# The tower's second layer in two alternating halves of 64 stationary rows, its bias added by VectorE

## What was changed

`hidden2` no longer has the bias matmul. Each of its four full-width matmuls (128 stationary columns, one per sample) becomes two with 64 each, which write the lower and upper 64 partitions of the result, in turn. The first of each half starts its accumulation. The bias row is loaded into all 128 partitions of a new table, as the third layer's weights already are. `finish` first adds this table to the result in a pass of its own, waits for that pass by a semaphore, and then runs the old pass on the sum. The row of ones, its memset and its semaphore go.

```diff
-        bt2_row_sb = sb("bt2_row_sb", [1, MLP2])
+        bt2_rows_sb = sb("bt2_rows_sb", [GROUP, MLP2])
...
-        ones_row = sb("ones_row", [1, GROUP])
+        biased = sb("biased", [GROUP, MLP2])
...
-            act.dma_start(bt2_row_sb[:], bt2_row).then_inc(mlp_in, 16)
+            act.dma_start(bt2_rows_sb[:], bt2_row.to_broadcast([GROUP, MLP2])).then_inc(mlp_in, 16)
...
                 dve.wait_ge(h2_done, g + 1)
-                nc.vector.scalar_tensor_tensor(weighed[:], h2_acc, 0.0, wt3_rows_sb[:], ALU.max, ALU.mult,
+                nc.vector.tensor_tensor(biased[:], h2_acc, bt2_rows_sb[:], ALU.add).then_inc(bias_added, 1)
+                dve.wait_ge(bias_added, g + 1)
+                nc.vector.scalar_tensor_tensor(weighed[:], biased[:], 0.0, wt3_rows_sb[:], ALU.max, ALU.mult,
                                                accum_out=scores_sb[:, bass.ds(g, 1)]).then_inc(mlp_free, 1)
...
-            nc.vector.memset(ones_row[:], 1.0).then_inc(ones_set, 1)
...
                 pe.wait_ge(h1_ready, MLP1 // P * (g + 1))
-                nc.tensor.matmul(h2_acc, ones_row[:], bt2_row_sb[:], start=True, stop=False)
                 for k in range(MLP1 // P):
-                    mm = nc.tensor.matmul(h2_acc, h1[:, k, :], wt2_sb[:, k, :], start=False,
-                                          stop=(k == MLP1 // P - 1))
+                    for a in range(2):
+                        some = slice(GROUP // 2 * a, GROUP // 2 * a + GROUP // 2)
+                        mm = nc.tensor.matmul(h2_acc[some, :], h1[:, k, some], wt2_sb[:, k, :], start=(k == 0),
+                                              stop=(k == MLP1 // P - 1))
                 mm.then_inc(h2_done, 1)
...
-            pe.wait_ge(ones_set, 1)
```

More of the change, by code:

```diff
@@ L166, in cin_tower @@
         score_ready = sem("score_ready")
-        ones_set = sem("ones_set")
+        bias_added = sem("bias_added")
         out_stored = sem("out_stored")
```

## The computation

```python
for W in (W0, W1, W2):                                     # W1, W2: (32, 64, 64)
    xk = relu(einsum('bmd,bhd,mhk->bkd', e, xk, W))
    outs.append(sum(xk, axis=2))
z = concatenate(outs, axis=1)                              # (1024, 192)
h = concatenate([z, dense_ctx], axis=1)                    # (1024, 208)
h = maximum(h @ W_top1 + b_top1, 0.0)                      # 512 wide
h = maximum(h @ W_top2 + b_top2, 0.0)                      # 256 wide: the layer of the change
y = h @ W_top3                                             # (1024, 1)
```

## Baseline

| what | value |
| --- | --- |
| median of 3 runs | 627.39 us |
| time of the profiled execution | 626.87 us |
| its span in the profile | 625.1 us |
| TensorE matmul (PE) busy | 609.5 us, 98% |
| VectorE (DVE) busy | 584.3 us, 93% |
| ScalarE (ACT) busy | 266.2 us, 43% |
| GpSimd (POOL) busy | 435.0 us, 70% |
| granted TensorE clock | 1.0 of full speed |
| DMA, mean rate | 169 GB/s |
| share of PE in the chain that ended last | 84% |

### One profiled run, no edit

The page is one execution under the profiler, slowest core; times in us unless marked ns, Lnnn a source line. Parts: engine busy times, 40 slices in busy tenths (PEclk is TensorE's granted clock), DMA queues, the critical chain, the costliest instruction groups (busy, mean ns, idle before and its releaser), DMA issues.

```text
span 625.1 us, 11610 instructions
## 1 busy us (share of the span) xinstructions
PE 609.5 (98%) x3722; PEld 260.5 (42%) x3722; DVE 584.3 (93%) x301; ACT 266.2 (43%) x1772; POOL 435.0 (70%) x262
## 2 busy tenths in 40 slices
PE   6899999999999999999999999999999999999998
PEld 2455656554333333333334333343334333333334
DVE  1588999989999999999999999999999999999995
ACT  0303020222173644717265471746438263654541
POOL 5778788788888888888888888888888880000000
PEclk9999999999999999999999999999999999999999
DMA  6547347758749184673928367380846739184200
GB/s 206 162 137 212 116 124 248 200 134 264 229 115 289 55 246 155 194 227 103 302 57 246 142 184 239 108 296 26 256 166 183 237 92 291 46 251 155 70 14 0
DMA packets 60871, 105.94 MB, mean 169 GB/s; under 512 B 16402, under 2 KB 28164, under 8 KB 60820
## 3 DMA queue, kind: packets, MB, share of 16 engines
q1 hardware_dynamic: 48306, 97.34, 49.1%
q10 hardware_dynamic: 4322, 5.88, 3.4%
q0 software_dynamic: 8192, 2.11, 3.3%
HBM read 72.55 MB, written 2.10 MB: 119 GB/s over the span
## 4 chain that ended last, share of the span: by engine, by line
PE 84%; DVE 7%; DMA 4%; issue 3%; POOL 1%; ACT 1%; SPq 0%; DVEq 0%
PE banks L895 55%; PE banks L783 8%; PE banks L868 7%; PE banks L764 5%; DVE prod L624 5%; DMA xrep<-x_scratch 2%; PE banks L794 2%; PE banks L906 2%; DVE prod L612 2%; PE banks L915 2%; POOL emb L253 1%; PE banks L913 1%; PE banks L832 1%; ACT squares L437 0%; DMA emb<-in_table,rows_sb 0%
## 5 line engine op out<-in xcount | busy, mean ns | idle before, releaser
L253 POOL DMA_INDIRECT emb<-in_table,rows_sb x256 | 434.5, 1697 | 77.9 <-issue 77.6
L612 DVE TENSOR_TENSOR prod<-xrep,yrep 128x2048 f32<-128x2048 f32 x207 | 458.5, 2285 | 6.2 <-PE banks L895 6.1
L895 PE MATMUL banks<-prod,w_sb 128*64 128x512 f32 x1664 | 373.4, 594 | 1.7 <-ACT y_all L501 0.8
L895 PEld LDWEIGHTS banks<-prod,w_sb 128*64 128x64 f32 x1664 | 116.7, 137 | 227.7 <-issue 213.3
L519 ACT ACTIVATE pieces_out<-y_all 128x16 f32<-128x16 f32 x800 | 159.0, 204 | 1.3
L519 ACT ACTIVATION_READ_ACCUMULATOR pieces_out<-y_all (+1 forms) x800 | 152.2, 190 | 0.0
L437 ACT ACTIVATE squares<-banks 128x1024 f32<-128x1024 f32 x60 | 58.2, 1024 | 82.9 <-PE banks L764 82.9
L868 PE MATMUL banks<-prod,w_sb 128*64 128x256 f32 x768 | 86.9, 381 | 2.9 <-DVE prod L624 2.0
L624 DVE TENSOR_TENSOR prod<-xrep,banks 128x2048 f32<-128x2048 f32 x28 | 62.0, 2281 | 10.8 <-DMA xrep<-x_scratch 8.9
L868 PEld LDWEIGHTS banks<-prod,w_sb 128*64 128x64 f32 x768 | 53.8, 137 | 35.2 <-issue 7.2
L783 PE MATMUL banks<-squares,w_sb 128*64 128x512 f32 (+1 forms) x272 | 63.7, 568 | 0.5 <-ACT squares L447 0.5
(11 more groups left out here) (53 smaller groups left out, 117.6 us busy)
## 6 DMA issues: line engine op xcount, KB each, us to landing
xrep<-x_scratch SPq DMA_DIRECT2D x112, 512.0 KB, 6.4
yrep<-y_all SPq DMA_DIRECT2D x94, 256.0 KB, 4.5
xrep<-x_scratch SPq DMA_DIRECT2D x32, 256.0 KB, 5.0
emb<-in_table,rows_sb POOLq DMA_INDIRECT x256, 3.9
yrep<-y_all ACTq DMA_DIRECT2D x10, 256.0 KB
yrep<-y_all SPq DMA_DIRECT2D x14, 128.0 KB
x_scratch<-emb SPq DMA_DIRECT2D x52, 32.0 KB
w_sb<-in_w ACTq DMA_DIRECT2D x2, 512.0 KB, 7.0
```

What stands on the lines that cost most here:

```text
L253: nc.gpsimd.indirect_dma_start(emb[slot][:, j * DIM:j * DIM + DIM], None, table, bass.IndirectOffsetOnAxis(ap=rows_sb[:, JS * p + j:JS * p ...
L612: nc.vector.tensor_tensor(prod[t % RING][:], xr[:, t:t + 1, :].to_broadcast([P, SS, COLS]), yr[:], ALU.mult).then_inc(prod_ready, 1)
L895: mm = nc.tensor.matmul(to[UNITS * c:UNITS * c + UNITS, :], w[:, t, s, :], prod[t % RING][:, s, HALF * c:HALF * c + HALF], start=(t == 0 a ...
```

## A guess before measuring

TensorE bounds the steady state, VectorE close behind; after the change VectorE becomes the limit. Five waits gain 2.75 us, the tail loses 0.84: 1.9 us gained, 627.4 - 1.9 = 625.5 us, range 624.2 to 627.1.

## On the chip

New time over old: 0.9954, so close to no change.

The kernel after the change takes 624.17 us (median of 8 runs, 622.93 to 625.94) against 627.38 us before (median of 8, 626.42 to 628.63). The ratio is 0.9954, with a 95% interval of 0.9940 to 0.9967: faster by 3.2 us. The two profiled executions differ by about as much: 624.11 us with a span of 622.3 us, against 626.87 us with a span of 625.1 us.

The account below looks back on a forecast made before the run.

Parts of the forecast that it names:

- That VectorE becomes the limit: Steady state: VectorE's slack of 1.07 us pays for the 0.52 us add, so the period shrinks 0.55 us, under TensorE's 0.65.
- That the first five groups gain and the tail pays back: Five waits before the tail gain 5 x 0.55 = 2.75 us; two more adds from 557.21 us on lose 0.84 us.
- the 0.84 us: Tail loss on VectorE: two adds of 0.52 us, less some 0.2 us that hide before TensorE wants the product.
- The slack of VectorE, 1.07 us per period: VectorE stands still once per period, for 1.07 us, waiting for a product buffer that TensorE still reads.
- The add was estimated at 0.52 us: VectorE's add over 128x256 per group: 0.42 us for a present pass that size, 0.52 us with the handover.
- TensorE's saving, 0.65 us per period: Second layer on TensorE per group: bias matmul and four full-width matmuls, 2.54 us, become about 1.81 to 1.92 us.
- the split by itself is nearly neutral: Second layer on TensorE: four full-width matmuls of 1.92 us become eight of 64 stationary rows, 1.81 us.
- Slower by a costly add: VectorE's add and wait cost 0.95 us; seven cost 6.65 us against 5.35 and 0.2; 628.5 us; slower: chance 0.05.
- The likeliest case: Whole kernel: 1.9 us gained, 625.5 us; faster by over 0.2% had chance 0.62.
- The wider bias load and the missing memset: Front of the kernel: a wider bias load and one memset fewer, effect left at zero.

## Afterwards

### Why the prediction had the right mechanism and too small a gain

**The main cause.** The kernel became 3.2 us faster (624.17 against 627.38 us; 2.8 us between the two profiled spans). TensorE had set the period, which is the time of two pairs, from one group's finish on VectorE to the next, and it has about 0.96 us less to do in one. VectorE had stood still in each period, and now adds the bias in that time. The bias matmul of 0.62 us is the largest part. The stretch from the first group's finish to VectorE's last product shrank by 2.19 us with the bias moved alone, by 0.98 us with the split alone, and by 2.72 us with both.

**That VectorE becomes the limit: right, and shown.** The prediction said that TensorE would give more than VectorE could use, and that VectorE would then set the period. After the change VectorE has no wait in the program loop that holds the first four groups, and the period is 72.555 us against 73.27 us before. With the add taken out VectorE waited again and the period fell to 72.3 us. With one more pass of 0.45 us per group the period rose by 0.46 us and the kernel took 627.78 us, all of the gain gone. Moving the bias alone leaves TensorE the limit, by little: 72.64 us.

**That the first five groups gain and the tail pays back: right, the 0.84 us by luck.** The prediction had a gain up to the last wait of VectorE, and a loss from the two adds behind it. The traces show 3.69 us gained at the finish of the sixth group, and 0.93 us of it lost by VectorE's last product. The forecast of 0.84 us was two adds of 0.52 us less 0.2 us that TensorE would hide. The adds measure 0.46 us there, and nothing of them is hidden: from VectorE's last product to the end the kernel takes 11.5 us before and after. The two errors nearly cancel.

**The slack of VectorE, 1.07 us per period: the step that failed in size.** The prediction took it from the idle time that the profile shows in front of one product. But nine products up to that wait took 21.07 us in the kernel before, and take 19.82 us without a wait, so the waiting cost 1.25 us. The difference of 0.18 us is 0.08 us of lost overlap between neighbouring products and a second pause of 0.10 us. The add was estimated at 0.52 us and measures 0.57 us in the loop and 0.46 us outside it, so it was not the error there. Of the 0.71 us by which the period shrank, 1.25 - 0.57 = 0.68 us are accounted for in this way, where 1.07 - 0.52 = 0.55 had been forecast. The four whole periods give 2.83 us between the first and the fifth group's finish, the next stretch, outside the loop, 0.82 us; less 0.93 us in the tail that is 2.72 us, where the prediction summed 2.75 - 0.84 = 1.9 us.

**TensorE's saving, 0.65 us per period: too low, without being the limit.** It measures 0.96 us. The prediction added the bias matmul to a layer it took as nearly unchanged. The layer's own matmuls take 1.73 instead of 1.92 us once no full-width matmul stands before them, and the contractions behind them take 8.58 instead of 8.73 us. So "the split by itself is nearly neutral" was wrong: alone it takes 0.20 us off a period. On top of the moved bias it took 0.53 us off the stretch, as VectorE became the limit before the rest of it could count. The TensorEngine Tiling (Array Packing) page of the Trainium skill, section Key Properties, states that changing the tiling mode drains TensorE. The trace is in keeping with it: the contractions are of 64 stationary columns, and they run 0.15 us longer behind a layer with 128 than behind one with 64. No run separates a drain from another cost of the change of width.

**Slower by a costly add: did not occur.** That way needed 0.95 us per add.

**The number.** Predicted were 625.5 us and 624.2 to 627.1; measured are 624.17 us, at the lower edge of the range and 0.03 us beyond it. The likeliest case fell short by 1.3 us. The corrected sum explains 0.8 us of this. The other half microsecond is the distance between the medians (3.2 us) and the stretch (2.72 us), and the change need not have made it. Runs in which the granted TensorE clock was not whole throughout are 1.1 to 2.0 us longer in the median. Only 2 of the 8 runs of the kernel after are of that kind, and 16 of the 25 runs of the kernel before that were timed with the experiments. Between runs at the whole clock alone the gain is 626.49 - 624.06 = 2.4 us. For the eight runs behind the 627.38 us the clock is not known, so how much of the half microsecond this is stays open. The wider bias load and the missing memset, which the prediction left at zero, show no effect: the first finish starts at 239.94 us before and at 239.90 us after, and between 239.44 and 240.21 us in all six traces.

### What to carry to other kernels

When two engines run nearly level, price a change on both, per period, and take the smaller of what one gives and what the other can spare; then look at the tail separately, where only one of them counts. The idle time shown in one wait can understate the slack, here 1.07 for 1.25 us: compare the same run of instructions with and without the stop. When a gain is as small as this one, compare the same stretch of two traces as well as the medians: the runs at a lower clock are 1.1 to 2.0 us longer here, and their share differs from kernel to kernel. To learn which engine limits after a change, add a known small pass to one of them: if the whole of it shows in the time, that engine has no slack left.

### What the runs showed of the hardware

**A busy TensorE does not tell that it is the limit.** The stretch from 245 to 530 us in the windows view (us, then PE, PEld, DVE, ACT, POOL busy, granted clock, DMA share, GB/s), the kernel before:

```profile
245.00:530.00 285.00, 285.00 (x1528) 107.95 (x1522) 280.65 (x139) 151.05 (x1102) 235.29 (x119) 1.00 0.60 182
```

and the kernel after, where VectorE sets the period:

```profile
245.00:530.00 285.00, 285.00 (x1572) 107.27 (x1570) 284.61 (x143) 151.91 (x1103) 230.54 (x118) 1.00 0.61 185
```

TensorE shows 285.00 us of 285.00 in both. VectorE's figure moved, from 280.65 to 284.61 us, but it does not name the limit either: with the bias moved alone, where TensorE still sets the period, it is 284.61 us too. And in the kernel without the add, where TensorE sets the period again, TensorE shows 284.56 us, less than where it is not the limit. The page Trainium Kernel Development and Optimization of the Trainium skill, section Performance Expectations, says that matmul busy time is a bad metric for how close a kernel is to roofline (the most that the hardware can do), because matmuls are pipelined. These rows show it to be no better for the question which engine limits.

**A full-width matmul among half-width ones costs its neighbours too.** The contractions behind it took 8.73 us instead of 8.58 us, in every kernel that had four whole matmuls there (before, bias moved alone) and in none that had the halves, and the eight halves took 1.88 us behind the bias matmul and 1.73 us without it. The first hidden layer, which has 128 stationary columns in every kernel here, does the same to the contractions behind it. In the kernel after:

```profile
403.83 1.98 PE banks L907 x16
405.82 13.88 PE banks L896 x64
```

Sixty-four records at 8.58 / 40 us would be 13.73 us; they take 0.15 us more.

**A wait on the engine's own result can cost 0.1 us more inside a loop.** In the kernel after, the gap between the add's end and the next pass is 0.14 us in the loop (240.32 to 240.46) and 0.03 us behind it (530.54 to 530.57). The view of line 669 has, for the loop's four times only, a register instruction of VectorE's queue, which I take to compute the value to wait for:

```profile
L669 DVEq FUSED_REGOPS  x4: 46/46/46, 240.4 to 458.0; - x4
```

It runs at 240.4 us, behind the add. In the kernel before, the one that belongs to the finish ran at 236.7 us, more than 3 us ahead of its pass, under a running product:

```profile
L667 DVEq FUSED_REGOPS  x4: 46/46/46, 236.7 to 456.2; - x4
```

The kernel in which VectorE copies the sum in one more pass has two such waits in one finish, and the register instruction only at the second of them, line 673:

```profile
L673 DVEq FUSED_REGOPS  x4: 46/46/46, 240.4 to 459.5; - x4
```

In its loop the first wait, without the instruction, leaves a gap of 0.04 us (239.94 to 239.98), and the second, with it, 0.14 us (240.40 to 240.54). So it is not the loop as such that costs the time. That the register instruction makes the gap fits all three traces; no run took it away from a wait and left the rest.

**Near the end the TensorE clock fell in some executions and not in others.** The last microseconds of the kernel before and of the kernel with the bias moved alone, in the windows view (columns as above) and in TensorE's timeline, where the row is the last group's second layer:

```profile
620.00:626.00 6.00, 2.93 (x23) 2.17 (x22) 0.59 (x2) 1.36 (x5) 0.00 (x0) 1.00 0.00 0
620.36 2.02 PE L976 MATMUL banks<-h,wt_sb 128*128 128x128 f32 x16
...
620.00:626.00 6.00, 2.55 (x15) 1.90 (x14) 0.00 (x0) 0.88 (x3) 0.00 (x0) 0.78 0.00 0
618.46 3.46 PE L977 MATMUL banks<-h,wt_sb 128*128 128x128 f32 x16
```

The granted clock is 1.00 in the first, all at 2.4 GHz, and 0.78 in the mean in the second, part of it at 1.2 GHz; the same sixteen records take 2.02 and 3.46 us. From VectorE's last product to the end it is 11.5 us in the three traces at the whole clock and 12.7 to 13.0 us in the three others. In one of these, the kernel with one more pass, the clock was also lower near the start (0.85 from 10 to 20 us). From 610 to 615 us, ahead of the fall, TensorE was busy for 4.73 us in the kernel with the bias moved, and for 4.74 us in the kernel after, whose clock stayed at 1.00 to the end. So its work there does not tell them apart, and what made the clock fall stays open.
